# Cross-attention block on eight cores: context keys ahead of the self attention, context values inside it, loads and fillers rearranged

## The chip, the cores and the metric

The kernel runs on the eight cores of one Trainium2 chip (two dies, cores 0 to 3 and 4 to 7). The 16 batch rows are divided, two to a core (members 0 and 1), and no core needs anything from another. The metric is the device time of the slowest core in microseconds, from which a median over runs is taken.

In each core TensorE (PE) multiplies, VectorE (DVE), ScalarE (ACT) and GpSimd (POOL) do the rest, and SyncE (SP) issues every transfer. Each engine takes its instructions in the order in which the program gives them and waits on semaphores.

## The reference

One transformer layer for x of 16 x 112 x 320 and a context of 16 x 375 x 192, with 20 heads of width 16:

```python
h1 = ln(x, n1);  x = attn(h1, h1,  q1, k1, v1, o1_w, o1_b) + x     # self attention, 112 keys
h2 = ln(x, n2);  x = attn(h2, ctx, q2, k2, v2, o2_w, o2_b) + x     # cross attention, 375 keys
h3 = ln(x, n3)
a, g = split(h3 @ ff_w1 + ff_b1)                                   # 320 -> 2 * 1280
out = (a * gelu(g)) @ ff_w2 + ff_b2 + x
```

attn projects queries, keys and values, takes softmax(q k / 4) over the keys for each head, and projects the joined heads out with a bias. All of it is float32.

## The kernel before

**Precision and the stacks.** Projections are fp32 matmuls. Scores are made from bf16 parts: each projected unit of keys or queries is split into three bf16 parts (ScalarE copies the first, VectorE subtracts it, ScalarE copies the second, GpSimd subtracts the last), and parts are stacked over 96 partitions, so that one bf16 matmul gives a score of fp32 quality. Two further rows, 96 and 97, hold minus the row maximum against ones, so that exp needs no other subtraction.

Keys get into their stack through a scratch in HBM: SP stores the parts (`store_parts`, line 239) and loads them back in stacked order (`load_key_stack`, line 248). k1_scr is for the self keys, k2_scr for the context keys. Queries of the self attention are stacked by bf16 matmuls with a selection matrix (`stack_self_queries`, line 470, the picks p0 to p9), those of the cross attention likewise (line 482).

**Units of work.** A context-key unit c{b}{m} (`context_keys`, four matmuls of 375 columns at line 345) projects 128 columns of the keys of member b; there are six. A context-value unit w{b}{jt} (`context_values`, four matmuls of 320 columns at line 354) projects 125 context tokens; there are six. kq0 to kq2 are the first projection of self keys and queries (30 matmuls, line 345), v0 and v1 the self values (12 matmuls, line 354). All of these, the transposes and the turns of the maxima share three PSUM banks in rotation; the list `DENSE` names their order, and each use waits until the one three before it was taken.

**The order on TensorE** is written out by hand. The first norm's transposes (line 330) with short fillers between them; kq0 to kq2; v0, v1; the picks; c00; a wait for the stacked self keys; maxima of the self scores (`self_max`, line 372, taken by VectorE at line 883) mixed with c01, c02, c10 and c11; then for each group of four heads scores (line 413), exp on ScalarE, values (line 428), mixed with c12, w00, w01, w02 and with fillers; output projection, second norm, cross queries; maxima of the cross scores (`cross_max`, line 385) with w10 among them; cross scores and values, with w11 and w12; last the feed-forward (`feed_up` at line 345, `feed_down` at line 502). A filler (`keep_busy`, line 316; `keep_busy_early`, line 322) is a matmul whose result nobody reads.

**The row maxima** leave by `send_negmax`: TensorE transposes them (m00, m01 for the self attention, m10a, m10b, m11a, m11b for the cross attention), VectorE writes them as two bf16 rows, SP transfers both into the stack of queries (line 264, nmrow). The first scores of a member wait for them.

**The order on SP** is one list too. x, the identity, the norm's columns; wkq, wvo, wkv, both contexts; rows of ones; wqo; stores of kq0 and kq1, the load of the self key stack; stores of c00; m00; c01, c02; m01; c10, c11, c12; the loads of both context-key stacks (three transfers each); w2, its bias, w1; then the four cross maxima and the output. SP waits in place for each thing that it has to send.

GpSimd sets the selection matrix and the ones in the value tiles, computes 1/sqrt(variance) for each norm (line 1030), and takes part 3 of each split.

Of the kernel before, what the change touches and what calls it, by code (L numbers as in the profile page):

```python
# [9 lines left out]
BF16 = mybir.dt.bfloat16  # L10
# [3 lines left out]
PB = B // CORES  # L14
# [36 lines left out]
DENSE = ["n00", "n01", "kq0", "kq1", "kq2", "v0", "v1", "p0", "p1", "p2", "p3", "p4", "p5", "p6", "p7", "p8", "p9",  # L51
# [85 lines left out]
def build(nc, x, ctx_t, wkq, wvo, wqo, wkv, w1, w2, o1_b, o2_b, b1, b2_rows, ln_cols, ident, out):  # L137
    with ExitStack() as top:
# [35 lines left out]

        q1_all, k1_all = sbt("q1_stack", [128, H, T], BF16), sbt("k1_stack", [128, H, T], BF16)
# [25 lines left out]
        pick_cleared = sem("pick_cleared")  # L201
# [18 lines left out]
        with nc.Block() as block:  # L220

            @block.sync
            def _(sp):
# [47 lines left out]
                load_tiles(wkq_s, wkq, D, wkq_loaded)  # L271
                load_tiles(wvo_s, wvo, D, wvo_loaded)
                sp.dma_start(wvo_s[64:65, 2, D:2 * D], o1_b).then_inc(wvo_loaded, 16)
                load_tiles(wkv_s, wkv, CTX, wkv_loaded)
                for b in MEMBERS:
                    load_context(b)
# [5 lines left out]
                load_tiles(wqo_s, wqo, D, wqo_loaded)  # L282
                sp.dma_start(wqo_s[64:65, 2, D:2 * D], o2_b).then_inc(wqo_loaded, 16)
# [5 lines left out]
                store_keys(0, 0)  # L289
                send_negmax("m00")  # L290
                store_keys(0, 1)
                store_keys(0, 2)
                send_negmax("m01")
                for m in range(KT):
                    store_keys(1, m)
                for b in MEMBERS:
                    load_keys(b)
# [13 lines left out]
            def _(pe):  # L311
# [7 lines left out]
                def keep_busy_early(count):  # L319

                    for _ in range(count):
                        pe.matmul(ps[:, MAX_BANKS[0], 0:D], xs[0][:, 0, 0:128], xs[0][:, 0], start=True, stop=True)  # L322
# [184 lines left out]
                pe.wait_ge(x_loaded[0], 16)  # L507
                keep_busy_early(2)
                pe.wait_ge(const_loaded, 32)
                norm_turn(0, 0)  # L510
                keep_busy_early(1)
                norm_turn(0, 1)
                keep_busy_early(2)
# [595 lines left out]
```

## Time and profile before

| | |
|---|---|
| median of 3 runs | 181.67 us (181.25 to 182.07) |
| span of the profiled execution, slowest core (7) | 179.0 us |
| spans of the eight cores | 172.5 to 179.0 us |
| TensorE busy | 162.5 us, 91% of the span |
| VectorE, ScalarE, GpSimd busy | 69.0, 52.8, 23.5 us |
| moved by transfers | 15.16 MB |
| chain that ended last | PE 64%, issue 16%, DMA 8%, DVE 7% |

The profiled execution's own time is its span and what lies around it; the difference of the median to this span is 2.7 us. The profile is of one execution, and shows the slowest core unless another is named.
### The profile page before, as it was taken

How to read it: one execution, taken by the hardware profiler on the slowest of the kernel's cores; microseconds unless marked ns; L12 is line 12 of the kernel's file. 1: busy time of each engine (PE TensorE's matmuls, PEld its weight loads, DVE VectorE, ACT ScalarE, POOL GpSimd, SP SyncE). 2: the span in 40 equal slices, each digit the busy share in tenths (PEclk: the TensorE clock that was granted, in tenths of full speed). 3: DMA queues.
4: the chain of work that ended last, by engine and by line, in shares of the span. 5: the costliest groups of instructions: out<-in, count | busy, mean ns of one | idle time of the engine just before them, and what ended most of it. 6: DMA issues, size and time to landing. Idle time of an engine off the chain costs nothing.

```text
span 179.0 us, 3115 instructions; the slowest of 8 cores (172.5 to 179.0 us)
## 1 busy us (share of the span) xinstructions
PE 162.5 (91%) x1264; PEld 113.0 (63%) x1264; DVE 69.0 (39%) x165; ACT 52.8 (30%) x119; POOL 23.5 (13%) x35
## 2 busy tenths in 40 slices
PE   3699999199999999999899499999799999999993
PEld 2266578054543455467666498755599898689881
DVE  2841224145422314352686344865711053410111
ACT  0502334202242242212342257723455441001100
POOL 7610320201222200010200100000300042300000
PEclk9999999855555557999999659999999999999999
DMA  4999725600202499999998000000000000000002
GB/s 84 225 242 229 146 58 110 128 22 1 84 14 58 92 173 171 148 172 235 354 405 144 3 0 5 4 3 0 4 0 4 0 4 0 0 0 4 0 0 64
DMA packets 8221, 15.16 MB, mean 85 GB/s; under 512 B 2093, under 2 KB 6447, under 8 KB 7599
## 3 DMA queue, kind: packets, MB, share of 16 engines
q1 hardware_dynamic: 8208, 14.97, 37.0%
q8 instruction: 10, 0.16, 0.4%
q14 instruction: 3, 0.02, 0.0%
HBM read 12.70 MB, written 2.16 MB: 83 GB/s over the span
## 4 chain that ended last, share of the span: by engine, by line
PE 64%; issue 16%; DMA 8%; DVE 7%; POOL 2%; ACT 1%; SPq 1%; POOLq 0%
PE ps L345 32%; PE ps L502 6%; PE ps L354 6%; PE ps L413 4%; PE ps L428 4%; DMA k_stack<-k_scr 4%; PE ps L316 3%; DMA k_scr<-parts 3%; DVE z L834 2%; PE ps L372 2%; POOL rstd L1030 1%; PE ps L385 1%; PE ps L330 1%; DMA x<-in_x 1%; PE ps L322 1%
## 5 line engine op out<-in xcount | busy, mean ns | idle before, releaser
L883 DVE TENSOR_REDUCE mx<-ps 112x1 f32<-112x375 f32 (+2 forms) x44 | 25.4, 611 | 13.8 <-PE ps L385 8.0
L345 PE MATMUL ps<-hT,w_s 128*128 128x112 f32 (+1 forms) x240 | 30.4, 278 | 0.2 <-DVE k_stack L1005 0.2
L345 PEld LDWEIGHTS ps<-hT,w_s 128*128 128x128 f32 (+1 forms) x240 | 28.3, 191 | 1.7 <-DVE hT L842 0.5
L754 ACT ACTIVATE probs<-ps 125x448 f32<-125x448 f32 (+1 forms) x40 | 21.2, 543 | 16.6 <-PE ps L413 15.9
L413 PEld LDWEIGHTS ps<-q_stack,k_stack 98*125 98x125 bf16 (+1 forms) x160 | 15.5, 161 | 9.0 <-issue 7.6
L413 PE MATMUL ps<-q_stack,k_stack 98*125 98x112 bf16 (+1 forms) x160 | 18.5, 250 | 2.5 <-DMA q_stack<-nmrow 2.5
L1037 POOL TENSOR_TENSOR parts<-rest,parts 128x375 bf16<-128x375 f32 (+3 forms) x11 | 9.7, 881 | 61.7 <-ACT parts L712 54.4
L345 PE MATMUL ps<-ctxT,wkv_s 128*128 128x375 f32 (+1 forms) x24 | 17.1, 833 | 0.0
L385 PE MATMUL ps<-k_stack,q_stack 96*112 96x375 bf16 x40 | 12.3, 358 | 1.1 <-DVE mx L883 0.9
L706 ACT CAST parts<-ps 128x375 bf16<-128x375 f32 (+3 forms) x9 | 4.2, 464 | 30.7 <-PE ps L345 30.7
L428 PE MATMUL ps<-probs,v_s 125*17 125x112 f32 (+1 forms) x320 | 12.9, 280 | 0.0
L851 DVE TENSOR_TENSOR rest<-ps,parts 128x375 f32<-128x375 f32 (+3 forms) x11 | 5.9, 537 | 15.2 <-ACT parts L706 15.2
L502 PE MATMUL ps<-w_s,q_stack 128*112 128x320 f32 x40 | 11.6, 432 | 0.0
L428 PEld LDWEIGHTS ps<-probs,v_s 125*17 125x17 f32 (+1 forms) x320 | 6.5, 99 | 6.0 <-issue 4.0
L759 ACT COPY ot<-ps 128x112 f32<-128x112 f32 x20 | 5.1, 253 | 17.2 <-PE ps L428 17.0
L354 PE MATMUL ps<-wkv_s,ctxT 128*125 128x320 f32 (+1 forms) x24 | 10.1, 522 | 0.0
L345 PEld LDWEIGHTS ps<-ctxT,wkv_s 128*128 128x128 f32 (+1 forms) x24 | 5.7, 296 | 6.8 <-issue 6.8
L1005 DVE COPY k_stack<-ps 128x448 f32<-128x448 f32 x5 | 3.1, 624 | 17.0 <-PE ps L345 17.0
L1030 POOL TENSOR_TENSOR rstd<-var_eps,neghalf 112x1 f32<-112x1 f32 x6 | 3.3, 551 | 47.3 <-DVE var_eps L830 47.3
L322 PE MATMUL ps<-x 112*128 112x320 f32 x10 | 6.2, 762 | 3.0 <-DMA x<-in_x 3.0
L345 PE MATMUL ps<-hT,wkq_s 128*128 128x224 f32 (+1 forms) x30 | 8.8, 430 | 0.0
L482 PEld LDWEIGHTS ps<-parts,pick 128*96 128x96 bf16 (+1 forms) x120 | 8.0, 138 | 1.2 <-issue 0.8
(71 smaller groups left out, 181.5 us busy)
## 6 DMA issues: line engine op xcount, KB each, us to landing
w_s<-in_w SPq DMA_DIRECT2D x1, 2560.0 KB
w_s<-in_w SPq DMA_DIRECT2D x1, 1600.0 KB, 20.2
k_stack<-k_scr SPq DMA_DIRECT2D x2, 703.1 KB, 11.3
k_scr<-parts SPq DMA_DIRECT2D x12, 93.8 KB
k_stack<-k_scr SPq DMA_DIRECT2D x2, 468.8 KB, 13.4
wkq_s<-in_wkq SPq DMA_DIRECT2D x1, 640.0 KB, 6.0
wvo_s<-in_wvo SPq DMA_DIRECT2D x1, 640.0 KB
wqo_s<-in_wqo SPq DMA_DIRECT2D x1, 640.0 KB
```

The source lines that it names most:

```text
L322: pe.matmul(ps[:, MAX_BANKS[0], 0:D], xs[0][:, 0, 0:128], xs[0][:, 0], start=True, stop=True)
L345: mm = pe.matmul(ps[0:m, dense.bank(use), j * width:j * width + width], w[0:r, kt, w0:w0 + m], xT[0:r, kt], start=kt == 0, stop=kt == len( ...
L354: mm = pe.matmul(ps[0:count, dense.bank(use), 0:D], xT[0:r, kt], w[0:r, kt, w0:w0 + D], start=kt == 0, stop=kt == len(rows) - 1)
L385: mm = pe.matmul(ps[0:N, max_bank(1, b, i) + j, 0:J], qs[1][0:STACK, h, b * N:b * N + N], k2s[b][0:STACK, h, :], start=True, stop=True)
L413: mm = pe.matmul(ps[0:(N, JW)[s], ST_BANKS[i % 2], hh * N:hh * N + N], keys, qs[s][:, h, b * N:b * N + N], start=True, stop=True)
L428: mm = pe.matmul(ps[32 * hh:32 * hh + VW, PV_BANK, 0:N], v, probs[0:(N, JW)[s], i % (2 * JT), hh * N:hh * N + N], start=jt == 0, stop=jt = ...
L482: mm = pe.matmul(ps[0:STACK, dense.bank(use), hh * N:hh * N + N], pick[0:ROWS[m], h, c], parts[unit % PART_SLOTS][0:ROWS[m], c, m * N:m * ...
L502: mm = pe.matmul(ps[0:N, ACC_BANKS[b], 0:D], uT[:, b, i, j * N:j * N + N], w2_s[:, t], start=t == 0, stop=t == FT - 1)
L754: act.activation(probs[0:keys, i % (2 * JT), :], ps[0:keys, ST_BANKS[i % 2], 0:4 * N], ACT.Exp, scale=SCALE).then_inc(exp_done, 1)
L851: dve.tensor_tensor(rest[u % REST_SLOTS][:, 0:c], ps[:, dense.bank(unit), 0:c], parts[u % PART_SLOTS][:, 0, 0:c], ALU.subtract).then_inc(d ...
L883: dve.tensor_reduce(dst, src, AX.X, ALU.max).then_inc(max_used, 1)
L1037: pool.tensor_tensor(p[:, 2, 0:c], rest[u % REST_SLOTS][:, 0:c], p[:, 1, 0:c], ALU.subtract).then_inc(part2_done, 1)
```

## The change

Seven things are changed at once.

- The first fillers are bf16 matmuls of 512 columns on a tile of ones (`warm`, in the memory of rest[1]), that need no load: 10, 2 and 3 of them instead of 2, 1 and 2 of fp32 matmuls on x.
- wkv and the context of member 0 are loaded right behind wkq, ahead of wvo; the context of member 1 comes behind wvo.
- On TensorE c00 and c01 stand right behind kq2, then the picks, then v0 and v1, then c02, c10, c11 and c12; only then comes the wait for the stacked self keys. In the self attention the value units w00 to w12 take the places of the key units and of the former value units; three fillers stand where w02 was. In the cross attention w10, w11 and w12 are gone without anything in their places.
- SP stores all three units of member 0 behind the load of the self key stack, then loads wqo, stores c10, sends m00, stores c11 and c12, loads the first context-key stack, sends m01, loads the second.
- ScalarE takes the norm's columns of member 0 ahead of the selection matrix, all splits, and all value units; VectorE keeps the norm's columns of member 1, the subtractions and the maxima.
- GpSimd waits for both normed members before it sets the value tiles to ones.
- `DENSE` follows the new order.

```diff
-DENSE = [..., "kq2", "v0", "v1", "p0", ..., "p9",
-         "c00", "c01", "m00", "c02", "c10", "c11", "m01", "c12", "w00", "ta00", ...]
+DENSE = [..., "kq2", "c00", "c01", "p0", ..., "p9",
+         "v0", "v1", "c02", "c10", "c11", "c12", "w00", "m00", "w01", "w02", "m01", "w10", "w11", "ta00", ...]
...
+        warm = rest[1][:, 0:256].bitcast(BF16)
...
                 load_tiles(wkq_s, wkq, D, wkq_loaded)
+                load_tiles(wkv_s, wkv, CTX, wkv_loaded)
+                load_context(0)
                 load_tiles(wvo_s, wvo, D, wvo_loaded)
                 sp.dma_start(wvo_s[64:65, 2, D:2 * D], o1_b).then_inc(wvo_loaded, 16)
-                load_tiles(wkv_s, wkv, CTX, wkv_loaded)
-                for b in MEMBERS:
-                    load_context(b)
+                load_context(1)
...
-                load_tiles(wqo_s, wqo, D, wqo_loaded)
-                sp.dma_start(wqo_s[64:65, 2, D:2 * D], o2_b).then_inc(wqo_loaded, 16)
...
                 load_key_stack(k1s[0:STACK], k1_scr, stack1_loaded)
-                store_keys(0, 0)
+                for m in range(KT):
+                    store_keys(0, m)
+                load_tiles(wqo_s, wqo, D, wqo_loaded)
+                sp.dma_start(wqo_s[64:65, 2, D:2 * D], o2_b).then_inc(wqo_loaded, 16)
+                store_keys(1, 0)
                 send_negmax("m00")
-                store_keys(0, 1)
-                store_keys(0, 2)
+                for m in range(1, KT):
+                    store_keys(1, m)
+                load_keys(0)
                 send_negmax("m01")
-                for m in range(KT):
-                    store_keys(1, m)
-                for b in MEMBERS:
-                    load_keys(b)
+                load_keys(1)
...
-                        pe.matmul(ps[:, MAX_BANKS[0], 0:D], xs[0][:, 0, 0:128], xs[0][:, 0], start=True, stop=True)
+                        pe.matmul(ps[:, MAX_BANKS[0], 0:512], warm[:, 0:128], warm, start=True, stop=True)
...
-                pe.wait_ge(x_loaded[0], 16)
-                keep_busy_early(2)
+                pe.wait_ge(warm_set, 1)
+                keep_busy_early(10)
                 pe.wait_ge(const_loaded, 32)
                 norm_turn(0, 0)
-                keep_busy_early(1)
+                keep_busy_early(2)
                 norm_turn(0, 1)
-                keep_busy_early(2)
+                keep_busy_early(3)
...
+                pe.wait_ge(ctx_loaded[0], 32)
+                pe.wait_ge(wkv_loaded, 32)
+                context_keys(0, 0)
+                context_keys(0, 1)
+                pe.wait_ge(pick_done, 6)
+                for j in range(SELF_PICKS):
+                    stack_self_queries(j)
                 pe.wait_ge(wvo_loaded, 48)
                 for b in MEMBERS:
                     tokens(f"v{b}", member(b), wvo_s, 0, ROWS, N)
-                pe.wait_ge(pick_done, 6)
-                for j in range(SELF_PICKS):
-                    stack_self_queries(j)
-                pe.wait_ge(ctx_loaded[0], 32)
-                pe.wait_ge(wkv_loaded, 32)
-                context_keys(0, 0)
+                context_keys(0, 2)
+                pe.wait_ge(ctx_loaded[1], 32)
+                for m in range(KT):
+                    context_keys(1, m)
...
-                context_keys(0, 1)
+                context_values(0, 0)
...
-                context_keys(0, 2)
+                context_values(0, 1)
...
-                context_keys(1, 0)
-                context_keys(1, 1)
+                context_values(0, 2)
                 pe.wait_ge(stack_ones, 48)
                 scores(0, 0, 0)
...
-                context_keys(1, 2)
+                context_values(1, 0)
...
-                context_values(0, 0)
+                context_values(1, 1)
...
-                context_values(0, 1)
+                context_values(1, 2)
...
-                context_values(0, 2)
+                keep_busy(3)
...
                 cross_max(0, 9)
-                context_values(1, 0)
                 cross_max(0, 10)
...
                 heads_turn(1, 0)
-                context_values(1, 1)
                 scores(1, 1, 0, 0)
...
                 cross_max(1, 19)
-                context_values(1, 2)
                 scores(1, 1, 0, 2)
...
+                dve.memset(warm, 1.0).then_inc(warm_set, 1)
                 dve.memset(ps[:, PV_BANK, 0:N], 0.0).then_inc(pv_cleared, 1)
...
                 for b in MEMBERS:
                     norm_rstd(0, b)
+                pool.wait_ge(z_done, PB)
                 pool.memset(v1s[:], 1.0)
```

## Rows read from the trace of the kernel before

**Rows 1.** Timeline of TensorE, core 7, start to self attention (start, us, what, times, idle before).

```profile
11.78 8.85 PE L345 MATMUL ps<-hT,wkq_s 128*128 128x224 f32 x30
20.56 4.03 PE L354 MATMUL ps<-wvo_s,hT 128*112 128x320 f32 x12
24.52 5.95 PE L470 MATMUL ps<-parts,pick 128*96 128x224 bf16 x60
30.31 1.63 PE L345 MATMUL ps<-ctxT,wkv_s 128*128 128x375 f32 x4
35.71 1.74 PE L372 MATMUL ps<-k_stack,q_stack 96*112 96x112 bf16 x16 [3.77 <-DMA k_stack<-k_scr]
37.24 3.12 PE L345 MATMUL ps<-ctxT,wkv_s 128*128 128x375 f32 x4
```

**Rows 2.** The page: granted TensorE clock of core 7, 40 slices of 4.475 us.

```profile
PEclk9999999855555557999999659999999999999999
```

**Rows 3.** Timeline of TensorE, core 0, at the first cross scores.

```profile
100.34 0.64 PE L413 MATMUL ps<-q_stack,k_stack 98*125 98x112 bf16 x4 [7.80 <-DMA q_stack<-nmrow]
```

**Rows 4.** Timeline of TensorE, core 7, at the first cross scores.

```profile
100.95 0.65 PE L413 MATMUL ps<-q_stack,k_stack 98*125 98x112 bf16 x4 [2.32 <-DMA q_stack<-nmrow]
```

**Rows 5.** Timeline of SP's queue, core 0: the cross maxima, m10a first.

```profile
88.37 40.33 SPq L264 DMA_DIRECT2D q_stack<-nmrow  x8
```

**Rows 6.** Timeline of SP's queue, core 7 (start, us over all issues, times).

```profile
3.06 0.59 SPq L227 DMA_DIRECT2D wkq_s<-in_wkq  x1
...
44.72 3.63 SPq L239 DMA_DIRECT2D k_scr<-parts  x6
...
61.36 6.01 SPq L248 DMA_DIRECT2D k_stack<-k_scr  x6
```

**Rows 7.** Windows, core 5 (stretch, length, busy of each engine, clock, DMA share, GB/s).

```profile
core 5: us, PE busy (x) PEld busy (x) DVE busy (x) ACT busy (x) POOL busy (x), PEclk, DMA share, GB/s
7.00:10.00 3.00, 1.09 (x6) 0.75 (x6) 3.00 (x5) 0.81 (x5) 2.53 (x4) 1.00 1.00 249
11.00:37.00 26.00, 25.96 (x66) 15.73 (x67) 2.88 (x5) 4.30 (x9) 2.67 (x3) 0.50 0.59 129
```

**Rows 8.** Timeline of TensorE, core 2, projections to cross maxima.

```profile
11.79 14.08 PE L345 MATMUL ps<-hT,wkq_s 128*128 128x224 f32 x30
...
33.28 7.13 PE L470 MATMUL ps<-parts,pick 128*96 128x224 bf16 x60
...
41.82 1.03 PE L372 MATMUL ps<-k_stack,q_stack 96*112 96x112 bf16 x16
...
51.28 0.41 PE L413 MATMUL ps<-q_stack,k_stack 98*112 98x112 bf16 x4
...
58.99 0.41 PE L413 MATMUL ps<-q_stack,k_stack 98*112 98x112 bf16 x4
...
89.89 0.53 PE L385 MATMUL ps<-k_stack,q_stack 96*112 96x375 bf16 x2
```

**Rows 9.** Timeline of VectorE, core 7: z of member 1 in the first norm.

```profile
6.46 2.49 DVE L834 TENSOR_SCALAR z<-x,mv,rstd 112x320 f32<-112x320 f32 x1 [0.67 <-POOL rstd L1030]
```

**Rows 10.** Transfers by line, core 7 (size, us from issue to landing).

```profile
wkq_s<-in_wkq SPq DMA_DIRECT2D x1, 160.0 KB, 7.0
```

**Rows 11.** Timeline of SP's queue, core 2: m00.

```profile
47.11 1.61 SPq L264 DMA_DIRECT2D q_stack<-nmrow  x2
```

**Rows 12.** Timeline of all engines, core 7, ahead of the feed-forward.

```profile
117.57 11.60 SPq L264 DMA_DIRECT2D q_stack<-nmrow  x4
...
119.38 1.43 PE L354 MATMUL ps<-wkv_s,ctxT 128*125 128x320 f32 x4
...
120.97 0.44 PE L413 MATMUL ps<-q_stack,k_stack 98*125 98x112 bf16 x4 [0.16 <-DMA q_stack<-nmrow]
...
127.39 0.51 PE L330 MATMUL ps<-eye,z 112*128 112x112 f32 x3 [0.92 <-DVE z L834]
```

**Rows 13.** Windows, core 7, while the context-key stacks are loaded.

```profile
62.00:70.00 8.00, 8.00 (x54) 4.36 (x54) 1.48 (x5) 2.93 (x7) 0.00 (x0) 0.56 0.95 158
```

**Rows 14.** Chain of waits, core 7: feed_down's first matmuls.

```profile
151.41 4.31 PE ps L502 x16
```

More of the change, by code:

```diff
@@ L48 @@
 KQ_BLOCKS = [(0, 1), (2,), (3, 4)]
-DENSE = ["n00", "n01", "kq0", "kq1", "kq2", "v0", "v1", "p0", "p1", "p2", "p3", "p4", "p5", "p6", "p7", "p8", "p9",
[3 rows of a table removed]
+DENSE = ["n00", "n01", "kq0", "kq1", "kq2", "c00", "c01", "p0", "p1", "p2", "p3", "p4", "p5", "p6", "p7", "p8", "p9",
[4 rows of a table added]
          "n20", "f00", "f01", "f02", "ta11", "tb11", "f03", "tc11", "f04", "o11", "n21", "f10", "f11", "f12", "f13",
@@ L200, in build @@
         pool_set, pv_cleared, stack_ones, pick_done = (sem(n) for n in ("pool_set", "pv_cleared", "stack_ones", "pick_done"))
-        pick_cleared = sem("pick_cleared")
+        pick_cleared, warm_set = sem("pick_cleared"), sem("warm_set")
         stats_done, aggr_done, var_done, rstd_done, z_done = (sem(n) for n in (
@@ L539, in _ @@
                 max_turn("m00")
-                context_keys(0, 2)
+                context_values(0, 1)
                 for g in range(2, G):
                     self_max(1, g)
-                pe.wait_ge(ctx_loaded[1], 32)
-                context_keys(1, 0)
-                context_keys(1, 1)
+                context_values(0, 2)
                 pe.wait_ge(stack_ones, 48)
@@ L763, in _ @@
                 act.wait_ge(const_loaded, 32)
+                norm_columns(0, 0)
                 for band, bands, part in RUNS:
@@ L767, in _ @@
                            .then_inc(pick_done, 1)
-                split(["kq0", "kq1", "kq2"])
+                split(["kq0", "kq1", "kq2", "c00", "c01"])
+                for j in range(1, SELF_PICKS, 2):
+                    take_self_queries(j)
                 act.wait_ge(pool_set, 2)
@@ L771, in _ @@
                     take_values(f"v{b}", v1s[:, b])
-                for j in range(1, SELF_PICKS, 2):
-                    take_self_queries(j)
-                split(["c00", "c01", "c02", "c10"])
+                split(["c02", "c10", "c11", "c12"])
+                for jt in range(JT):
+                    take_values(f"w0{jt}", v2s[:, 0, jt])
                 for b in MEMBERS:
@@ L777, in _ @@
                         exps(0, b, g)
+                        if (b, g) in ((0, 2), (0, 3), (1, 3)):
+                            jt = [(0, 2), (0, 3), (1, 3)].index((b, g))
+                            take_values(f"w1{jt}", v2s[:, 1, jt])
                         if g:
@@ L788, in _ @@
                 split(["q1"])
-                take_values("w10", v2s[:, 1, 0])
                 exps(1, 0, 0, range(2))
@@ L804, in _ @@
                 take_heads(1, 0, G - 1)
-                take_values("w11", v2s[:, 1, 1])
                 exps(1, 1, 0, range(2))
-                take_values("w12", v2s[:, 1, 2])
                 exps(1, 1, 0, range(2, JT))
@@ L937, in _ @@
                 dve.wait_ge(const_loaded, 32)
-                for b in MEMBERS:
-                    norm_columns(0, b)
-                for unit in ("kq0", "kq1", "kq2"):
+                norm_columns(0, 1)
+                for unit in ("kq0", "kq1", "kq2", "c00", "c01"):
                     part_rest(unit)
@@ L943, in _ @@
                     take_self_queries(j)
-                part_rest("c00")
+                for unit in ("c02", "c10", "c11", "c12"):
+                    part_rest(unit)
                 for g in range(G):
                     take_max(0, 0, g)
-                part_rest("c01")
                 take_max(0, 1, 0)
                 negmax_rows("m00")
-                take_max(0, 1, 1)
-                part_rest("c02")
-                for g in range(2, G):
+                for g in range(1, G):
                     take_max(0, 1, g)
-                part_rest("c10")
                 negmax_rows("m01")
-                part_all("c11")
-                part_all("c12")
-                take_values("w00", v2s[:, 0, 0])
                 divide_heads(0, 0)
-                take_values("w01", v2s[:, 0, 1])
                 heads_columns(0, 0)
-                take_values("w02", v2s[:, 0, 2])
                 add_residual(0, 0)
```

7 rows, old and new, of the table DENSE are left out of this document.

## The prediction

> **What bounds the kernel now.** I read the spans of the eight cores first, then the timeline of TensorE from its start, the granted clock by stretches, the queue of SP, and last the places where TensorE waits for a transfer. The time is that of the slowest core, core 7, with a span of 179.0 us; the median of the runs is 181.67, so 2.7 us lie outside the span, and I add them at the end.
>
> On core 7 the projections run without a gap from 11.78 us. Then TensorE waits 3.77 us at 35.71 for the stacked self keys [rows 1]. Behind that wait the granted clock is 0.5, that is 1.2 GHz, for seven slices and parts of two, some 33 us [rows 2], and TensorE's line has no further wait in them: one context-key unit takes 3.12 us there and 1.63 before the wait [rows 1]. Still this is not what sets the end. Core 0 reached the first cross scores early and then stood 7.80 us [rows 3], core 7 stood 2.32 us [rows 4]. What ended both waits is the transfer of the first cross maxima (m10a). On core 0 it was issued at 88.37 [rows 5] and used at 100.34. The stream ahead of it in the queue is: context keys back from scratch, w2, b2, w1. So the stage up to the first cross scores ends with the transfers: first key-stack load issued at 61.36, first cross scores at 100.95, 39.6 us later [rows 4, 6]. After that point core 7 needs 179.0 - 100.95 = 78.05 us, and TensorE is the bound.
>
> One thing more decides, the clock itself. On core 5 TensorE was busy 1.09 of 3.00 us between 7 and 10 us, with the clock at 1.00; from 11 to 37 us it had 0.50, though it was busy 25.96 of 26 us [rows 7]. On core 2 the 30 matmuls of the key and query projection took 14.08 us against 8.85 on core 7 [rows 1, 8]: the low level too. So fp32 projections alone do not bring the 2.4 GHz back, here for over 20 us, while the bf16 picks did. And core 7 lost the level behind a wait of 2.32 us [rows 2, 4].
>
> **The change, part by part.**
>
> *Start.* z of the second member took 2.49 us beside GpSimd's memset [rows 9]; with that memset behind it I expect 0.5, so z is there at about 7 us instead of 9. The bf16 filler (10 of 512 columns, 512/1.2 GHz = 0.43 us each, an estimate from the level) covers 1.2 to 5.5 us, two and three more the places beside the turns. Then TensorE needs wkq: issued at 3.06, landed 7.0 us later, at 10.1, and nothing ahead of it in the queue changes [rows 6, 10]. The first projection starts at 10.1 instead of 11.8, a gain of 1.7. But the fillers end near 8.5 to 9, so up to 2 us without work stand just before the projection: what core 5 had when it lost the level. I expect the low level in the projections on about half the cores (before: two of eight), and only the slowest core counts.
>
> *Such a core.* Start 10.1; projection 14.1, to 24.2; two context-key units at 3.12, to 30.4; the picks 7.13, to 37.6, and they bring the clock back; values 4.03; four context-key units at 1.63, to 48.1 [rows 1, 8]. The key stack has landed long before (issued from about 25 us, 35.7 before), so the wait of 3.77 us is gone: 0. Self maxima to the issue of m00: core 2 needed 47.11 - 41.82 = 5.3 us [rows 8, 11], hence 53.4. Issue to use of such a pair: 120.97 - 117.57 = 3.4 us [rows 12], first self scores at 56.8. Between the first self scores and those of the second member lie 58.99 - 51.28 = 7.7 us [rows 8]; one unit of fill is exchanged for another. So they are wanted at 64.5.
>
> *The added wait.* In SP's order m01 now stands behind six stores and the load of the first key stack. m00's pair takes 1.6 us to issue, six stores 3.63 [rows 6, 11]: the load starts at 58.6. It is 96 x 20 x 375 x 2 bytes = 1.44 MB; the same stream moved 158 GB/s between 62 and 70 us [rows 13], so 9.1 us, and with 1 us to land m01 is there at 68.7. scores(0,1,0) waits 4.2 us, and behind it in TensorE's order stand the values, turns and fillers of the stage. Bounds: 0, if small transfers pass large ones (core 0's m10a did not), and 7, if it takes from issue to use what core 0's m10a took, 12.0 us [rows 3, 5]. From there core 2 needed 89.89 + 0.53 - 58.99 = 31.4 us [rows 8]. Off come 0.8 (a value unit for three fillers) and 0.2 (w10: the maxima on VectorE take its place): 30.4. The lost clock costs up to 1 - 1.63/3.12 = 0.48 us for each us at the low level; where short waits lie between I take 0.43: with 7 us of it, 3. First cross scores: 68.7 + 30.4 + 3 = 102.1. The transfers: 58.6 + 39.6 = 98.2, no longer last. VectorE's freed copies and ScalarE's added ones (about 0.45 each) lie under TensorE: 0; if that cover went, 6 x 0.45 = 2.7.
>
> *Behind the first cross scores.* 78.05 on core 7, 1 less where the low level is short: 77.3. w11 and w12 leave, 1.43 us each [rows 12]. This gives nothing: m11a lands at 120.97 in any case, and the turn at 127.39 waits for z, which hangs on the output projection. In their places TensorE stands: 1.6 us before 120.97 (119.38 to 120.97), then, with w12's 1.43 us gone and the turn of m11b still to come, an estimated 1.2, and the 0.92 before 127.39. These are 2.1 us of 2.4, on every core, right before the feed-forward. The waits of 3.77 and 2.32 us on core 7 and core 5's stretch of little work all ended at 0.50 [rows 1, 2, 4, 7]; the lone 0.92 us here did not [rows 2, 12]. The feed-forward begins with fp32 column blocks between short score groups, close to what did not bring the level back on cores 2 and 5. Bounds: 0, and 0.48 x 24 = 12 us if it lasts from 127.4 until feed_down's matmuls at 151.4 [rows 14]. I take 14 us at the low level, 6.
>
> Sum: 102.1 + 77.3 + 6 + 2.7 = **188.1 us**.
>
> **A rule against a row.** The rows say that fp32 projections kept core 5 at 0.50 [rows 7]. The Trainium skill (TensorE: Matmul & The Clock Gate, "Why this matters for your kernels") asks only that TensorE be kept busy without gaps to have the full clock, whatever the matmuls are. By that rule every core would soon be high in its projections, and the feed-forward would recover at once: that is the fourth case below, 172 us. The traces bear it out on six of eight cores and not on two.
>
> **The rivals.**
> 1. Forecast, 0.50: low level in the projections and again ahead of the feed-forward, 188. Own range 182 to 197.
> 2. The second loss does not come or is short, 0.15: 188 - 6 = 182. For: 0.92 us did no harm before.
> 3. All cores start high, the feed-forward falls, 0.15. Projection to 19.0 (8.85), units 3.3, picks 5.95, values 4.03, units 6.5: 38.7; m00 issued 44.0, load 49.2, m01 59.3, cross scores 59.3 + 30.4 + 2.5 = 92.2 (transfers 88.8): 92.2 + 77.3 + 6 + 2.7 = 178.
> 4. As 3, with no loss behind, 0.20: 172. For: the bf16 filler starts 1.8 us earlier than x lands, and fills better. This is the faster side, and it is decided by the level at 10 to 20 us on the worst core.
>
> That the change does not remove the wait at 35.71 I exclude: its work now covers the landing by 5 us or more.
>
> **How the numbers follow.** Predicted 188, that of the likeliest case. The range 171 to 197 takes in all four but the tails of 1 and 4. A difference within 0.5% (180.8 to 182.6) is about what a measurement of this kernel can't tell from none. Faster: all of 4, 0.12 of 3, 0.03 of 2: 0.35. Same: 0.07 of 2, 0.01 of 3: 0.08. Slower: 0.57.
>
> **What the changed profile would show.** The matmuls of the first projection begin near 10 us, and their 30 take about 14 us on some core. No wait for the self key stack. A wait of about 4 us for nmrow at the first scores of the second member. No wait, or a short one, at the first cross scores. A granted clock of 0.50 beginning around 25 us after those. I am wrong if the projections run high on all eight cores, or if the waits in w11's and w12's places leave the clock alone.

## The result, and the profile after

The changed kernel takes 197.38 us (median of 5 runs, 196.29 to 200.64), the kernel before 182.07 beside it (181.25 to 182.93): a ratio of 1.083, 95% interval 1.073 to 1.093. The forecast said slower, 188.0 against 181.67, or 3.5%; the time came out 9 us later than that and just beyond the upper end of the range, 197. Medians are over all runs, ratios over those in which neither die as a whole was slowed. The profiled execution took 196.29 us, of which the span of the slowest core is 194.2.

First the spans, as before. All eight cores but core 3 are slower than the slowest of before (179.0), and two stand out, 1 and 7; the others lie at 180 to 184.

```profile
core 1: 194.2 us, clock 0.842
...
core 3: 177.0 us, clock 0.923
...
core 7: 191.4 us, clock 0.831
```

The line of the granted clock on the page, for core 1, answers [rows 2]: a low stretch in the projections, a short one of 6.8 us in the self attention, and a long one that was not there before, late in the kernel. The lone 7 in the middle is 3.4 us at 0.50 just behind the first cross scores, where the waits nearby are of 0.48 and 0.50 us.

```profile
PEclk9955555999999957999999799985555579999999
```

The timeline of TensorE on core 1, to the end of the added wait, answers [rows 1, 8]. Columns: start, duration, engine, line, operation, result and operands, count, and in brackets the idle time before it and what ended that. Lines stand some 3 lower in the text than before.

```profile
10.85 14.24 PE L348 MATMUL ps<-hT,wkq_s 128*128 128x224 f32 x30 [2.56 <-DMA wkq_s<-in_wkq]
25.02 6.26 PE L348 MATMUL ps<-ctxT,wkv_s 128*128 128x375 f32 x8
31.21 7.51 PE L473 MATMUL ps<-parts,pick 128*96 128x224 bf16 x60
38.56 3.94 PE L357 MATMUL ps<-wvo_s,hT 128*112 128x320 f32 x12
42.43 6.68 PE L348 MATMUL ps<-ctxT,wkv_s 128*128 128x375 f32 x16
49.04 1.03 PE L375 MATMUL ps<-k_stack,q_stack 96*112 96x112 bf16 x16
...
57.65 0.38 PE L416 MATMUL ps<-q_stack,k_stack 98*112 98x112 bf16 x4 [1.11 <-issue]
...
72.18 0.62 PE L416 MATMUL ps<-q_stack,k_stack 98*112 98x112 bf16 x4 [7.49 <-DMA q_stack<-nmrow]
```

The 30 matmuls of the projection took 14.24 us here and 13.7 on core 7, and 7.7 on the other six. The wait of 3.77 us for the self key stack is gone: the maxima start at 49.04 without one. In its place stands the wait for m01, 7.49 us here and 2.9 to 9.4 on the other cores. SP's queue on core 1 shows why (it answers [rows 5, 6]).

```profile
53.88 1.61 SPq L267 DMA_DIRECT2D q_stack<-nmrow  x2
55.54 3.64 SPq L242 DMA_DIRECT2D k_scr<-parts  x6
59.29 1.95 SPq L251 DMA_DIRECT2D k_stack<-k_scr  x3
61.28 1.57 SPq L267 DMA_DIRECT2D q_stack<-nmrow  x2
62.97 1.40 SPq L251 DMA_DIRECT2D k_stack<-k_scr  x3
```

m01 was issued from 61.28 and used at 72.18. Between its issue and its landing the second key-stack load (62.97) and w2 (64.41) were queued too. The last transfer of the first load (issued at 60.8; size and us from issue to landing below) landed at 71.5, so the load as a whole took 12.2 us, and m01 came right behind it. What the queue moved on core 1 meanwhile, in the last column (GB/s), answers [rows 13]:

```profile
k_stack<-k_scr SPq DMA_DIRECT2D x1, 234.4 KB, 10.7
```

```profile
59.00:62.00 3.00, 3.00 (x38) 1.43 (x30) 0.00 (x0) 1.88 (x6) 0.00 (x0) 1.00 0.67 145
62.00:66.00 4.00, 2.36 (x24) 0.99 (x16) 0.00 (x0) 1.39 (x5) 0.00 (x0) 1.00 1.06 191
66.00:72.00 6.00, 0.00 (x0) 0.00 (x0) 0.00 (x0) 0.00 (x0) 0.00 (x0) 0.72 1.04 169
```

Now the places of w11 and w12 on core 1 (they answer [rows 12]), and the clock by stretches of the same core.

```profile
123.73 0.44 PE L416 MATMUL ps<-q_stack,k_stack 98*125 98x112 bf16 x4 [1.13 <-DMA q_stack<-nmrow]
...
128.97 0.26 PE L397 MATMUL ps<-eye,mx 112*8 112x112 f32 x1 [1.36 <-DVE mx L889]
130.15 0.82 PE L333 MATMUL ps<-eye,z 112*128 112x112 f32 x3 [0.92 <-DVE z L840]
```

```profile
core 1: us, PE busy (x) PEld busy (x) DVE busy (x) ACT busy (x) POOL busy (x), PEclk, DMA share, GB/s
11.00:34.00 23.00, 23.00 (x53) 13.01 (x54) 3.36 (x6) 5.17 (x11) 4.46 (x5) 0.50 0.59 131
...
110.00:130.00 20.00, 16.38 (x246) 12.01 (x238) 13.50 (x33) 10.34 (x23) 1.37 (x2) 1.00 0.01 2
131.00:157.00 26.00, 26.00 (x222) 23.52 (x225) 2.24 (x5) 6.79 (x15) 0.00 (x0) 0.50 0.01 1
158.00:194.00 36.00, 33.17 (x229) 27.98 (x228) 9.38 (x25) 4.72 (x11) 4.58 (x7) 1.00 0.03 9
```

The three waits lie within eight microseconds, the level is 1.00 up to 130 and 0.50 behind it, and it stays there for 27 us; from 131 on TensorE has no gap in it. All eight cores have this stretch: it begins between 116 and 131 us and lasts 24 to 31 us on seven of them and 14 on core 3, the fastest.

Core 1 against the forecast, term by term (us):

| | forecast | measured |
|---|---|---|
| first projection starts | 10.1 | 10.85 |
| its 30 matmuls | 14.1 | 14.24 |
| first self scores | 56.8 | 57.65 |
| load of the first key stack issued | 58.6 | 59.29 |
| wait for m01 | 4.2 | 7.49 |
| m01 used | 68.7 | 72.18 |
| from there to the first cross scores | 33.4 | 32.8 |
| first cross scores | 102.1 | 104.93 |
| from there to the end of the span | 77.3 + 6 | 89.3 |
| outside the span | 2.7 | 2.1 |

Against the profiled execution (196.29) the sum misses by 8.2: 2.8 ahead of the first cross scores, 6.0 behind them, less 0.6 outside.

### The profile page after: what moved, and what is told of

Read it like the earlier page. It is cut to its first block, busy times and chain, and to the rows that moved or that the text cites. A ratio compares the mean times of both kernels' runs of the same rounds, so it can differ in the third digit from the quotient of the medians.

```text
span 194.2 us, 3129 instructions; the slowest of 8 cores (177.0 to 194.2 us)
## 1 busy us (share of the span) xinstructions
PE 171.5 (88%) x1272; PEld 121.6 (63%) x1272; DVE 63.4 (33%) x156; ACT 56.7 (29%) x129; POOL 23.5 (12%) x35
## 4 chain that ended last, share of the span: by engine, by line
PE 64%; issue 13%; DMA 10%; DVE 6%; SPq 5%; POOL 1%; ACT 0%; POOLq 0%
PE ps L348 35%; PE ps L505 6%; PE ps L357 5%; DMA q_stack<-nmrow 5%; PE ps L431 4%; DMA wkq_s<-in_wkq 4%; PE ps L473 4%; PE ps L416 4%; PE ps L319 3%; DVE mx L889 3%; SPq L242 1%; SPq L267 1%; PE ps L388 1%; PE ps L333 1%; SPq L251 1%
## 5 line engine op out<-in xcount | busy, mean ns | idle before, releaser
L348 PE MATMUL ps<-hT,w_s 128*128 128x112 f32 (+1 forms) x240 | 38.1, 321 | 0.2 <-DVE k_stack L1003 0.2
L348 PEld LDWEIGHTS ps<-hT,w_s 128*128 128x128 f32 (+1 forms) x240 | 35.4, 230 | 1.9 <-issue 0.6
L348 PE MATMUL ps<-hT,wkq_s 128*128 128x224 f32 (+1 forms) x30 | 14.2, 633 | 2.6 <-DMA wkq_s<-in_wkq 2.6
L431 PE MATMUL ps<-probs,v_s 125*17 125x112 f32 (+1 forms) x320 | 14.6, 312 | 0.4 <-ACT ot L762 0.3
L388 PE MATMUL ps<-k_stack,q_stack 96*112 96x375 bf16 x40 | 12.2, 350 | 2.1 <-DVE mx L889 1.9
L348 PEld LDWEIGHTS ps<-hT,wkq_s 128*128 128x128 f32 (+1 forms) x30 | 8.4, 318 | 8.3 <-issue 4.9
L348 PE MATMUL ps<-ctxT,wkv_s 128*128 128x375 f32 (+1 forms) x24 | 12.9, 656 | 0.0
L431 PEld LDWEIGHTS ps<-probs,v_s 125*17 125x17 f32 (+1 forms) x320 | 8.1, 113 | 5.9 <-issue 3.6
L348 PEld LDWEIGHTS ps<-ctxT,wkv_s 128*128 128x128 f32 (+1 forms) x24 | 4.4, 227 | 7.8 <-issue 7.8
L357 PE MATMUL ps<-wkv_s,ctxT 128*125 128x320 f32 (+1 forms) x24 | 8.9, 471 | 0.0
L505 PEld LDWEIGHTS ps<-w_s,q_stack 128*112 128x112 f32 x40 | 6.7, 177 | 3.0
```

The source lines that it names most:

```text
L348: mm = pe.matmul(ps[0:m, dense.bank(use), j * width:j * width + width], w[0:r, kt, w0:w0 + m], xT[0:r, kt], start=kt == 0, stop=kt == len( ...
L357: mm = pe.matmul(ps[0:count, dense.bank(use), 0:D], xT[0:r, kt], w[0:r, kt, w0:w0 + D], start=kt == 0, stop=kt == len(rows) - 1)
L388: mm = pe.matmul(ps[0:N, max_bank(1, b, i) + j, 0:J], qs[1][0:STACK, h, b * N:b * N + N], k2s[b][0:STACK, h, :], start=True, stop=True)
L431: mm = pe.matmul(ps[32 * hh:32 * hh + VW, PV_BANK, 0:N], v, probs[0:(N, JW)[s], i % (2 * JT), hh * N:hh * N + N], start=jt == 0, stop=jt = ...
L505: mm = pe.matmul(ps[0:N, ACC_BANKS[b], 0:D], uT[:, b, i, j * N:j * N + N], w2_s[:, t], start=t == 0, stop=t == FT - 1)
```

## The experiments

Every kernel was run beside the kernel before on the same chip; where the runs allow an interval, the ratio is given with it. "Behind" is the time from a core's first cross scores to the end of its span. A "fall" is a stretch at 0.50 that begins ahead of the feed-forward, near the places of w11 and w12. The diffs are shortened.

### E1: w11 and w12 put back

```diff
-                context_values(1, 1)          # among the self scores; likewise context_values(1, 2)
+                keep_busy(4)
...
                 heads_turn(1, 0)
+                context_values(1, 1)
                 scores(1, 1, 0, 0)
...
                 cross_max(1, 19)
+                context_values(1, 2)
                 scores(1, 1, 0, 2)
```

> One part of the change undone: the context values w11 and w12 go back ahead of the feed-forward, with four bf16 fillers each in the places that they leave in the self attention. Theory A (the waits of 1.13, 1.36 and 0.92 us in their places drop the granted clock ahead of the feed-forward): no stretch at 0.50 begins between 116 and 131 us on any core, the time from the first cross scores to the end falls from 81 to 89 us to about 78, and the time from 197.4 to about 187. Theory B (the level falls there for another cause, as the later arrival of everything): the stretch stays, 197 within 1.

Measured: 182.85 us against 181.19 before, ratio 1.011 (0.999 to 1.024). No core has a low stretch between 100 us and the end; behind was 81.2 to 89.3 us over the cores in the changed kernel and is 75.3 to 76.8 here. The same piece of core 1's timeline and its clock:

```profile
117.27 1.43 PE L357 MATMUL ps<-wkv_s,ctxT 128*125 128x320 f32 x4
...
121.99 1.43 PE L357 MATMUL ps<-wkv_s,ctxT 128*125 128x320 f32 x4
...
125.14 0.51 PE L333 MATMUL ps<-eye,z 112*128 112x112 f32 x3 [0.92 <-DVE z L844]
```

```profile
115.00:150.00 35.00, 33.59 (x377) 27.24 (x376) 13.65 (x38) 13.74 (x30) 4.58 (x7) 1.00 0.01 2
```

Of the three waits only the 0.92 is left, and the level holds. By the ratios (1.083 and 1.011) this one part of the change costs 13 us of the 15 that the whole change loses. The edit also puts eight fillers where w11 and w12 stood in the self attention; E2 does without them. Theory A holds, and by more than it expected (183 for 187).

### E2: fillers in the places of w11 and w12

```diff
+                def fill_unit(use, count):     # bf16 fillers that take and give back one turn of the three banks
...
                 heads_turn(1, 0)
+                fill_unit("x0", 7)
...
                 cross_max(1, 19)
+                fill_unit("x1", 8)
...
                 max_turn("m11b")
+                fill_unit("x2", 5)
                 norm_turn(2, 0)
```

> The changed kernel with bf16 fillers of 384 columns in the three places: 7 behind the heads' turn, 8 behind the last cross maximum, 5 between the turn of m11b and that of z. Theory A: as with w11 and w12 back, the level stays at 1.00, and the part behind the first cross scores is 78 to 79 us on every core; about 187. If it is the work of w11 and w12 as such that matters and not the idle time, nothing moves: 197. If only some of the three waits count, the stretch at 0.50 is gone on some cores alone and the time stays above 190.

Measured: 184.1 us, ratio 1.018 (1.006 to 1.030). Between 116 and 131 us no core falls; behind is 75.2 to 75.4 us on the cores without a low stretch in it.

```profile
108.93 1.30 PE L331 MATMUL ps<-pick 128*96 128x384 bf16 x7
...
113.44 1.46 PE L331 MATMUL ps<-pick 128*96 128x384 bf16 x8
...
115.52 0.98 PE L331 MATMUL ps<-pick 128*96 128x384 bf16 x5
116.61 0.51 PE L343 MATMUL ps<-eye,z 112*128 112x112 f32 x3
```

Those are core 3's. Work whose result nobody reads does what w11 and w12 did, and behind is the same to 0.3 us (75.3 to 75.5 on the cores of the run with w11 and w12 back that had no low stretch in it). That their leaving by itself is worth nothing is shown by the few cores that kept the three waits and did not fall. Core 4 of E4 (further down) has waits of 1.09, 1.36 and 0.92 us, no fall, and 75.2 us behind, as with the places filled; core 3 of E11 likewise.

```profile
115.71 0.26 PE L397 MATMUL ps<-eye,mx 112*8 112x112 f32 x1 [1.36 <-DVE mx L889]
```

```profile
110.00:130.00 20.00, 16.98 (x229) 14.76 (x231) 7.69 (x22) 8.57 (x18) 1.38 (x2) 1.00 0.01 2
```

So the forecast's sentence was right, and the loss is the level alone: the changed kernel's cores 0, 2 and 6, with 27.3 us at 0.50, have 87.5 us behind, 12.3 more.

### E6: the kernel before, without w11 and w12

```diff
-                context_values(1, 1)
                 scores(1, 1, 0, 0)
...
-                context_values(1, 2)
                 scores(1, 1, 0, 2)
```

> The kernel before, with context values w11 and w12 left out altogether (their part of the output is then not computed; 2 x 1.43 us of work less, nothing else changed). Theory A (idle in their places drops the granted clock ahead of the feed-forward): the kernel gets slower for doing less, a stretch at 0.50 of 14 to 27 us begins near the turn of z, and the time is 181 + 4 to 10 = 185 to 191. Theory B (work left out, waits of the same sum in its place): 181 within 1.

Measured: 192.47 us against 181.03, ratio 1.063 (1.053 to 1.073): 11.4 us slower for doing 2.9 us less (the kernel leaves out w11 and w12, so that part of its output is not computed). All eight cores fall ahead of the feed-forward, six of them for 24 to 34 us, one for 14, one for 3. Core 2:

```profile
119.00:151.00 32.00, 30.34 (x225) 25.95 (x223) 5.68 (x15) 7.76 (x17) 1.38 (x2) 0.50 0.01 1
```

The mechanism needs nothing else of the change. On core 2 the fall came at 118.2, right behind one wait of 1.36 us for m11a and ahead of the later ones, so all three waits are not always needed.

### E7 and E10: fillers in some of the three places

```diff
+                fill_unit("x0", 7)                             # first run: this one alone
...
+                fill_unit("x1", 8)  and  fill_unit("x2", 5)    # second run: these alone
```

> The changed kernel with fillers in w11's place alone (7 behind the heads' turn, where 1.13 us were idle). Theory A says that the level falls over the sum of the idle time close together: 1.36 and 0.92 us stay, 2.3 of some 4 us, so it still falls on most cores, time 195 to 198. If the first wait is what matters: no stretch at 0.50, about 184.

> The changed kernel with fillers in the second and third place alone (8 behind the last cross maximum, 5 behind the turn of m11b); 1.13 us stay idle in w11's place. If the idle time around the turn of m11b (1.36 + 0.92 us) drops the level, no core has a stretch at 0.50 there and the time is that with all three places filled, 184. If the sum of all three is what counts, some cores still fall: 190 to 197.

Measured: 196.31 us (median of 6 runs) with the first place filled, 186.26 (median of 5, 183.7 to 199.7) with the other two. In the first, three of eight cores still fell, for 27 to 31 us (core 2 from 127); in the second one did, for 3.4 us. The longest run of the second has no profile, and what made it long stays open.

The changed kernel's own profile, in which every core fell, is the extreme. Five profiles have all three waits (the change, E3, E4, E11, E12), and in them 34 of 40 cores fell. With 2.3 us of idle time left it was 3 of 8, with 1.1 us 1 of 8, and in the three kernels with all three places filled (E2, E5, E9) 0 of 24. So less idle time makes the fall rarer, but it stays a chance and not a threshold. Whether the sum counts, or that the last two waits stand close together, these two runs do not separate. The expectation of 195 to 198 for the first holds as a time, though it had most cores falling; since the slowest core counts, three were enough. The second lies between its two.

### E12: a burst of fillers behind the fall

```diff
+                fill_unit("x3", 24)
                 pe.wait_ge(w1_loaded, 48)
                 for block in range(12):               # first column blocks of the feed-forward
```

> The changed kernel with a burst of 24 bf16 fillers of 384 columns just ahead of the first column blocks of the feed-forward, that is behind the point where the granted clock has fallen (24 x 0.32 us = 7.7 us of added work at 0.50, 3.9 at 1.00). It measures what brings the level back. Theory A (dense bf16 work does, fp32 column blocks between short score groups do not, which is why the low stretch lasts 24 to 31 us instead of the 14 forecast): the low stretch shrinks to 7 to 14 us on every core; what it saves, some 16 x 0.43 = 7 us, about pays for the burst, time 197 within 3. Theory B (it lasts a fixed time whatever runs): 24 to 31 us stay and the time is 197 + 7 = 204.

Measured: 190.37 us, ratio 1.048 (1.038 to 1.058), against 1.083 for the changed kernel without it: 4 us or more of added work made it 6 to 7 us faster. Low stretches there last 0 to 7 us in place of 14 to 31. Core 2 fell with the same waits and came back within the burst:

```profile
115.90 0.26 PE L407 MATMUL ps<-eye,mx 112*8 112x112 f32 x1 [1.36 <-DVE mx L900]
117.08 0.82 PE L343 MATMUL ps<-eye,z 112*128 112x112 f32 x3 [0.92 <-DVE z L851]
...
119.55 5.94 PE L331 MATMUL ps<-pick 128*96 128x384 bf16 x24
```

```profile
117.00:119.00 2.00, 1.92 (x27) 1.27 (x27) 1.45 (x6) 0.00 (x0) 0.00 (x0) 0.50 0.04 9
119.00:122.00 3.00, 3.00 (x16) 2.10 (x13) 0.00 (x0) 0.54 (x1) 0.00 (x0) 0.50 0.00 1
122.00:125.00 3.00, 3.00 (x15) 2.05 (x14) 0.00 (x0) 0.00 (x0) 0.00 (x0) 0.77 0.00 0
125.00:150.00 25.00, 24.83 (x283) 22.05 (x281) 5.82 (x16) 9.61 (x21) 3.73 (x7) 1.00 0.01 1
```

What stands behind the fall decides how long it lasts. Fp32 column blocks between short score groups keep TensorE busy for 26 of 26 us at 0.50 and mostly do not bring the level back: of the 29 falls in the four profiles with all three waits and no burst, 24 lasted 13.6 us or more and five 3.4. With 24 dense bf16 matmuls behind it none of five lasted more than 6.8. Theory A's mechanism, though its numbers (7 to 14 us on every core, 197 within 3) were too high; on three cores there was no fall at all.

### E3: m01 ahead of the load

```diff
-                load_keys(0)
                 send_negmax("m01")
+                load_keys(0)
                 load_keys(1)
```

> The changed kernel with m01 sent ahead of the load of the first key stack. Theory A (m01 is late for it stands behind 1.44 MB in the queue): the wait of 7.49 us on core 1 (3 to 9 us on the others) is gone, the level does not fall there, the first cross scores come at about 97.5 instead of 104.9 on a core like core 1, and the time is 197.4 - 7.4 = 190. Rival B (the transfers behind it then end last, as in the kernel before): a wait of some 3 us for the first cross maxima takes its place, 193. Rival C (small transfers pass the large ones, and m01 is late for another reason): no change, 197.

Measured: 190.51 us (median of 4 runs, before 181.19). On every core the first scores of the second member come 7 us behind those of the first, with no wait for m01. SP on core 1, and TensorE's first cross scores there:

```profile
57.21 1.56 SPq L267 DMA_DIRECT2D q_stack<-nmrow  x2
58.88 3.21 SPq L251 DMA_DIRECT2D k_stack<-k_scr  x6
```

```profile
92.76 0.37 PE L388 MATMUL ps<-k_stack,q_stack 96*112 96x375 bf16 x1 [0.50 <-DVE mx L889]
96.18 0.65 PE L416 MATMUL ps<-q_stack,k_stack 98*125 98x112 bf16 x4 [3.05 <-DMA q_stack<-nmrow]
```

The first cross scores come at 96.2 to 98.0 on the four cores low in their projections and at 88 to 89 on the others; in the changed kernel it was 105 and 93 to 96. The time is theory A's, but rival B's wait is there too: 3 us on core 1, 5.66 on core 5, behind the stream of keys and weights. With m01 out of the way the transfers are what ends last again. Five of the eight cores fell for 27 to 31 us, two for 3.4 and one not at all.

### E4 and E11: the start

```diff
-                keep_busy_early(3)      # just before the wait for wkq
+                keep_busy_early(12)     # first run
...
-                pe.wait_ge(warm_set, 1)  and 10, 2, 3 bf16 fillers of 512 columns
+                pe.wait_ge(x_loaded[0], 16)  and 2, 1, 2 fp32 fillers on x   # second run, as in the kernel before
```

> The changed kernel with 12 bf16 fillers of 512 columns instead of 3 just before the wait for wkq, about 1.9 us more at the high level. Theory A (the little work just before the first projection drops the level, by chance on some cores): all eight cores run the 30 matmuls of the first projection in 7.7 us, the slowest core loses its 12 us, and the time is about 186. Rival B (fp32 projections drop the level by themselves on some cores): some cores still take 14 us, and the time stays at 197 or is up to 1 us longer.

> The changed kernel with the fillers of the kernel before at its start (2, 1 and 2 fp32 fillers of 320 columns on x, the first not before x has landed at about 3 us). Theory A (the chance of the low level in the projections hangs on how much TensorE does just before them): more cores than two of eight run the projections in 13 to 14 us, but the slowest core is as slow as before, 197 within 2. If the bf16 fillers of the change do nothing for the level, the count is the same, two of eight, and the time too. If they are what brings low cores about, the count falls and the time with it, below 192.

Measured: 188.16 us (median of 6 runs, forecast about 186) with the long filler, 189.29 (median of 4, 186.1 to 196.8) with the old one. With the long filler all eight cores run the projection high. Core 7:

```profile
7.38 2.75 PE L325 MATMUL ps<-rest 128*128 128x512 bf16 x12
9.97 7.60 PE L348 MATMUL ps<-hT,wkq_s 128*128 128x224 f32 x30
```

In all the profiles of kernels with the change's start (the change itself and six of these runs) 22 of 56 cores ran the projection low; in the three with the start of before 8 of 24; with the long filler (here and in the two kernels below) 0 of 24. In the 56, the wait for wkq just before the projection tells them apart in part: of the 13 cores where it was under 1.5 us none ran the projection low, of the 43 where it was longer (up to 2.75) 22 did. With the long filler it was 0 to 0.83. So theory A holds for the long filler. A likely reason why the change's three bf16 fillers do so little, not tested by itself, is their length: at the full level they last 0.81 us.

With the old filler (1.3 to 2.2 us of fp32 work, a wait of 0 to 1.85 behind it) 1 of 8 cores was low, and of theory A's two parts neither came: more low cores, and 197. What came is the third case of the expectation, a lower count and a time below 192. Its four runs point the same way: 3 of their 32 cores have a span above 189 us, against 13 of 40 in the five runs of the changed kernel, and in the profiles of these two kernels and of E7 such a span is always that of a core low in both places. So the change's start is probably worse than the old one, by up to 8 us here. But the kernels before, with the old start, have 8 of 24 low, so it is not settled.

### E8: the kernel before, with its own wait filled

```diff
+                keep_busy(20)
                 pe.wait_ge(stack1_loaded, 16 * len(RUNS))
```

> The kernel before with 20 bf16 fillers of 384 columns in the wait of 3.77 us for the stacked self keys. The level should stay at 1.00 there, and the 27 to 34 us at 0.50 behind it be gone on the cores that had them. Theory A (the transfers bound the stage up to the first cross scores, so that this low stretch costs little): the first cross scores move from about 100 to 97 at the earliest, with a longer wait for m10a, time 181 - 0 to 3 = 178 to 181. Theory B (the low level sets the stage): first cross scores some 12 us earlier, time about 170.

Measured: 182.77 us against 181.03, ratio 1.004 (0.998 to 1.009). The low stretch behind that wait is gone on every core. Core 0:

```profile
31.02 3.45 PE L316 MATMUL ps<-pick 128*96 128x384 bf16 x20
35.13 1.03 PE L372 MATMUL ps<-k_stack,q_stack 96*112 96x112 bf16 x16 [0.66 <-DMA k_stack<-k_scr]
...
93.22 0.64 PE L413 MATMUL ps<-q_stack,k_stack 98*125 98x112 bf16 x4 [9.76 <-DMA q_stack<-nmrow]
```

Neither theory was whole. The first cross scores came 7 us earlier on the cores high in the projections (90 to 93 in place of 96 to 101), and still behind a wait of 9.76 us for the stream, which is issued behind the same work and so moved with it. The time did not move, for three other cores ran the projection low, had their first cross scores at 100 to 103 and spans of 177 to 180; core 1 fell ahead of the feed-forward (183.4), though its only waits above a quarter of a microsecond between 100 and 118.5 us were 0.27 and the 0.92 for z. So the wait that the change removes cost this kernel nothing that a slowest core would show, and w11 and w12 make that fall rare, not impossible (1 of 24 cores in the profiles of the kernel before, E1 and E8).

### E5 and E9: all three edits, and w2 behind the maxima

```diff
                 keep_busy_early(12); send_negmax("m01") ahead of load_keys(0); fill_unit x0, x1, x2
...
-                w2, b2 issued ahead of w1                # second run only
+                w2, b2 issued behind send_negmax("m11b")
```

> The changed kernel with all three edits: 12 fillers at the start, m01 ahead of the load, fillers in the three places ahead of the feed-forward. If the three losses are separate and add, every core is like core 5 of the run with m01 ahead (projections in 7.7 us, no wait for m01, first cross scores at about 88.7 behind a wait of some 5 us for m10a, 74 us behind them): span about 166, time about 169, faster than the kernel before by 7%. If one loss only takes the place of another (the slack is eaten by the transfers, or the level falls anyway), it stays above 178.

> The kernel with all three edits, and w2 and b2 (1.6 MB) issued behind the last maxima instead of ahead of w1. Theory A (with m01 out of the way the stream of keys and weights is what the first cross scores wait for): the wait for m10a of about 4 us and the 7 us at 0.50 around it are gone, first cross scores at about 84 instead of 87.5, 72.5 us behind them instead of 74.5, span of most cores about 157 to 160; 169.2 - 4 = 165. Rival (w2 then lands too late for the down projection, or a core whose level falls in the self attention sets the end as core 1 did at 167.9): 168 to 170.

Measured: 169.16 us, ratio 0.934 (0.927 to 0.940); with w2 behind, 163.32, ratio 0.902 (0.899 to 0.905). The spans of the second:

```profile
core 2: 160.3 us, clock 0.989
...
core 5: 157.8 us, clock 1.000
```

Those are the slowest and the fastest core. SP on core 3, the four cross maxima and then w2:

```profile
80.00 30.49 SPq L267 DMA_DIRECT2D q_stack<-nmrow  x8
110.55 0.74 SPq L305 DMA_DIRECT2D w_s<-in_w  x1
```

The first run shows that the three losses add: by the ratios (those of the medians for E3 and E4) the edits took off 12, 6 and 8 us each alone, and 27 together. The second takes 1.6 MB out of the stream that the first cross scores waited for (they come at 83 to 85 us, without a wait for m10a on any core), issues it from 110.55, and gains 6 more. With the idle time at the start and ahead of the feed-forward filled and two transfers moved (m01 and w2), the changed kernel is 10% faster than the kernel before. How much of that is owed to the change stays open: the kernel before with the same start filler and w2 moved was not run.

## Why the prediction missed, step by step

The mechanism was right and both signs that it gave of being wrong stayed away. Two terms were too small: the length of the low stretch ahead of the feed-forward ("I take 14 us at the low level, 6"; 27 us and 12 came) and the landing of m01 ("9.1 us, and with 1 us to land"; 12.9 came).

- **What bounds the kernel before** [rows 3 to 6]: held in part. On each core of the kernel before the transfers ended last at the first cross scores (waits of 2.0 to 9.9 us; 9.76 on core 0 of E8). Every core has one of two low stretches, in the projections (cores 2 and 5) or behind the key-stack wait (the other six), and both kinds stand at the slow end: 178.8 (core 5) and 179.0 (core 7).
- **Start**: z took 0.45 us in place of 2.49, close to the 0.5 forecast; the projection started at 10.85 on core 1 and 9.1 to 10.5 on the others. "About half the cores" low was two of eight in this profile, 22 of 56 in all; the slowest core was one of them, as said. In all seven profiles with the change's start filler at least two cores were low.
- **Key-stack wait gone, first self scores at 56.8**: held, 57.65.
- **The added wait**: right in kind and mis-sized, 7.49 us for 4.2, above even the upper bound of 7. The forecast gave the first stack's 1.44 MB the queue to itself at 158 GB/s. From 59 to 72 us the queue moved some 2.2 MB (145, 191 and 169 GB/s in three stretches), so the rate was there, but some 0.8 MB of it was not this load. That can be the rest of the six stores issued from 55.54 (0.56 MB in all), the second stack (issued from 62.97) and w2 (64.41); the trace does not say in what shares. The step that failed is "9.1 us, and with 1 us to land": it took 12.9 from the issue of the load to the use of m01. From its own issue m01 took 10.9 us, within the 12.0 of the bound, but it was issued at 61.28, later than the forecast had it.
- **The low stretch around that wait** ("with 7 us of it, 3"): held on core 1, 6.8 us. On the other cores it was 10 to 20 us.
- **w11 and w12 leave, gain 0**: held; 75.2 us behind with the three waits and no fall, 75.2 to 75.5 with the places filled.
- **"I take 14 us at the low level, 6"**: this is the term that carried the miss. The forecast named the place, the waits (1.6, 1.2 and 0.92; measured 1.13, 1.36 and 0.92) and the sign, and then took half of its upper bound of 12. Seven of eight cores had 24 to 31 us, where the upper bound had 24; the 27 us of core 1, at 0.44 for each, are 12. The row for it was there: [rows 7] shows a core that stayed low for 26 us in fp32 work, and the prediction itself says that the feed-forward begins with such work. With eight cores and the slowest counting, the long case was the likely one: in the four profiles named under E12, 24 of 32 cores had 13.6 us or more.
- **The range**: each bound was in the text, but only one at a time in the sum. Both at their upper ends give 188 + 6 + 3 = 197, so the range stopped where the time came out, at 197.38.
- **Rule against row**: the Trainium skill (TensorE: Matmul & The Clock Gate, "Why this matters for your kernels") asks for continuous work to have the full clock. Core 1 was busy 26.00 of 26 us and had 0.50. Here the row decided, and E12 adds that bf16 work in the same place does bring it back.
- **Rivals**: E2 and E4 bring about the cases of rivals 2 and 3. Rival 2 (no second loss) was put at 182 and E2 took 184.1; rival 3 (all cores start high, the feed-forward falls) was put at 178 and E4 took 188.2, again for the size of that fall: its core 7 had 90.5 us behind. Rival 4 (neither) was put at 172; no run has it on all cores, but core 4 of E4 is such a core, with a span of 168.5.

## What to carry to other kernels

Work that is moved out of a place where other engines are waited for takes its cover with it. Add up the idle time that it leaves within a few microseconds, and if the engine's clock is at stake, ask what comes next: if that is work which did not bring the level back elsewhere in the same trace, price the low level to the end of that work, not half of it. A small transfer issued between two large ones waits for more than the one in front of it. And where a program waits for the slowest of eight cores, a loss that strikes a third of them is nearly always in the time: the low start struck 22 of 56 cores, and at least two in each of the seven profiles.

## What the runs showed of the hardware that was not expected

- Three waits of 1.13, 1.36 and 0.92 us within eight microseconds dropped the level to 0.50 on all eight cores of the changed kernel, and on 34 of 40 in the five profiles that have them; 2.3 us of them on three of eight; 1.1 us on one of eight; 0.92 on one of 24.
- A TensorE without a gap can stay at 0.50: 26.00 of 26 us in fp32 column blocks of 112 columns between bf16 score groups. With 24 bf16 matmuls of 384 columns in the same place no such stretch lasted more than 7 us, in place of 14 to 31.
- Leaving 2.9 us of matmuls out of the kernel before made it 11.4 us slower.
- A fixed count of fillers covers less time the higher the level is: the same three fillers of 512 columns last 0.81 us at 1.00, and ten of them 4.45 us where most ran at the lower level.
